# Four graph layers on one core: the edge weights are multiplied by the directions on ScalarE instead of VectorE

### What is the reference?

```python
f_s, f_v = _lin(s_in, v_in, W1_s, W1_v, node_attr)      # fields of the nodes, gated by node_attr
h = silu(edge_scalars @ fcW1 * c1)
w = h @ fcW2 * c2                                        # 192 weights of an edge
wA, wB, wC, wD = w[:, :64], w[:, 64:128], w[:, 128:160], w[:, 160:192]
xs, xv = f_s[edge_src], f_v[edge_src]
y0, y1 = edge_attr[:, :1], edge_attr[:, 1:4]             # the directions: 1 + 3 numbers of an edge
outA = wA * xs * y0
outD = wD * einsum('eud,ed->eu', xv, y1) * INV3
outB = wB[:, :, None] * xs[:, :, None] * y1[:, None, :]
outC = wC[:, :, None] * xv * y0[:, :, None]
agg = segment_sum(concat(outA, outD, outB, outC), edge_dst)
...
x = layernorm(x + cos * sc + sin * conv)
```

### What was edited?

The two VectorE products that make `wy` go. ScalarE makes `wy` in eight scaled copies (2 tiles, 4 directions, 96 columns each), between its copies of the two totals. The gated directions are written in layer 0, one pair ahead, into the table of fields `meta_all` (which grows from 24 to 32 columns), and layers 1 and 2 take them from the rows that are loaded anyway. The three columns per tile of the destination move from 18 to `DST_AT`.

```diff
-MW = 24
+MW = 32
+SRC_AT, Y_AT, DST_AT = 14, 18, 26
...
+                    if within(q, 1, NPAIR + 1):
+                        k1, t1 = back(k, turn, 1)
+                        act.wait_ge(w_ready, edge_count(l, q - 1))
+                        if l == 0:
+                            act.wait_ge(y_ready, edge_count(l, q - 1))
+                        else:
+                            act.wait_ge(meta_in[k1], slot_count(l, k1, t1) * 16)
+                        wait(act, msg_ready, edge_count(l, q - 3))
+                        alone(act, passed["act"])
+                        y_at = Y_AT if G == 1 else 6
+                        for t in range(2):
+                            for h in range(4):
+                                w_at = t * 192 + (96 if h else 0)
+                                last = nc.scalar.activation(wy[:, k1 % 2, t, h, :], bank[2][:, w_at:w_at + 96], ACT.Copy,
+                                                            scale=meta[:, k1, y_at + 4 * t + h:y_at + 4 * t + h + 1])
+                        last.then_inc(wy_ready, 1)
...
+                    def gate_directions(ahead):
+                        ka, ta = back(k, turn, -ahead)
...
+                        dve.wait_ge(gathered[ka], slot_count(l, ka, ta) * 32)
...
+                        nc.vector.tensor_copy(meta[:, ka, SRC_AT:SRC_AT + 2], xg[:, ka % XGR, 0:2])
+                        nc.vector.tensor_copy(meta[:, ka, SRC_AT + 2:SRC_AT + 4], xg[:, ka % XGR, 2 * XW - 4:2 * XW - 2]).then_inc(src_attr, 1)
...
+                        nc.vector.tensor_tensor(meta[:, ka, Y_AT:Y_AT + 8].rearrange("p (t c) -> p t c", t=2),
+                                                meta[:, ka, 6:14].rearrange("p (t c) -> p t c", t=2),
+                                                of_src.to_broadcast([P, 2, 4]), ALU.mult).then_inc(y_ready, 1)
...
+                        nc.vector.tensor_copy(meta_all[:, bass.ds(pair, 1), SRC_AT:Y_AT + 8].rearrange("p o c -> p (o c)"),
+                                              meta[:, ka, SRC_AT:Y_AT + 8])
...
-                        nc.vector.tensor_tensor(yv[:, k2], sh, of_src.to_broadcast([P, 2, 4]), ALU.mult)\
-                            .then_inc(y_ready, 1)
...
-                    dve.wait_ge(w_ready, edge_count(l, q))
-                    wt = bank[2][:, 0:384].rearrange("p (t c) -> p t c", t=2)
-                    nc.vector.tensor_tensor(wy[:, k2, :, 0, :], wt[:, :, 0:96], y[:, :, 0:1].to_broadcast([P, 2, 96]), ALU.mult)
-                    nc.vector.tensor_tensor(wy[:, k2, :, 1:4, :],
-                                            wt[:, :, None, 96:192].to_broadcast([P, 2, 3, 96]),
-                                            y[:, :, 1:4, None].to_broadcast([P, 2, 3, 96]), ALU.mult).then_inc(wy_ready, 1)
+                    if l == 0 and isinstance(q, int) and q == 0:
+                        gate_directions(0)
+                    if l == 0 and within(q, 0, NPAIR - 1):
+                        gate_directions(1)
```

More of the change, by code:

```diff
@@ L239, in build @@
         xT = nT[:, :, 0:3 * P]
-        yv = sb("yv", [P, 2, 2, 4])
         msg = sb("msg", [P, 2, 2, 4, MF])
@@ L1017, in totals @@
                             nc.scalar.activation(of_extra[:, t:t + 1], tb[t][:, 0:1], ACT.Copy,
-                                                 scale=meta[:, kk, 18 + 3 * t:19 + 3 * t]).then_inc(extra_gated, 1)
+                                                 scale=meta[:, kk, DST_AT + 3 * t:DST_AT + 1 + 3 * t]).then_inc(extra_gated, 1)
                             act.wait_ge(extra_gated, 2 * q - (7 - t))
@@ L1025, in totals @@
                                 last = nc.scalar.activation(to[:, slot, t, 2 + g * F:2 + (g + 1) * F], tb[t][:, g * F:(g + 1) * F],
-                                                            ACT.Copy, scale=meta[:, kk, 19 + 3 * t + g:20 + 3 * t + g])
+                                                            ACT.Copy, scale=meta[:, kk, DST_AT + 1 + 3 * t + g:DST_AT + 2 + 3 * t + g])
                         last.then_inc(tot_out[t], 1)
@@ L1306, in running_sums @@
                         last.then_inc(scanned, 1)
+                    def gate_directions(ahead):
+                        ka, ta = back(k, turn, -ahead)
+                        pair = q + ahead if isinstance(q, int) else dve.snap(q + ahead)
+                        dve.wait_ge(meta_in[ka], slot_count(l, ka, ta) * 16)
+                        dve.wait_ge(gathered[ka], slot_count(l, ka, ta) * 32)
+                        alone(dve, passed["dve"])
+                        nc.vector.tensor_copy(meta[:, ka, SRC_AT:SRC_AT + 2], xg[:, ka % XGR, 0:2])
+                        nc.vector.tensor_copy(meta[:, ka, SRC_AT + 2:SRC_AT + 4], xg[:, ka % XGR, 2 * XW - 4:2 * XW - 2]).then_inc(src_attr, 1)
+                        dve.wait_ge(src_attr, edge_count(l, q + ahead))
+                        of_src = meta[:, ka, SRC_AT:SRC_AT + 4].rearrange("p (t c) -> p t c", t=2)[:, :, 0:1]
+                        nc.vector.tensor_tensor(meta[:, ka, Y_AT:Y_AT + 8].rearrange("p (t c) -> p t c", t=2),
+                                                meta[:, ka, 6:14].rearrange("p (t c) -> p t c", t=2),
+                                                of_src.to_broadcast([P, 2, 4]), ALU.mult).then_inc(y_ready, 1)
+                        dve.wait_ge(y_ready, edge_count(l, q + ahead))
+                        alone(dve, passed["dve"])
+                        nc.vector.tensor_copy(meta_all[:, bass.ds(pair, 1), SRC_AT:Y_AT + 8].rearrange("p o c -> p (o c)"),
+                                              meta[:, ka, SRC_AT:Y_AT + 8])
                     if within(q, 2, NPAIR + 2):
@@ L1311, in edge_vectors @@
                         return
[L1312 to L1324, removed]
-                        nc.vector.tensor_tensor(yv[:, k2], sh, of_src.to_broadcast([P, 2, 4]), ALU.mult)\
-                            .then_inc(y_ready, 1)
[L1327 to L1331, removed]
-                    dve.wait_ge(w_ready, edge_count(l, q))
-                    wt = bank[2][:, 0:384].rearrange("p (t c) -> p t c", t=2)
-                    nc.vector.tensor_tensor(wy[:, k2, :, 0, :], wt[:, :, 0:96], y[:, :, 0:1].to_broadcast([P, 2, 96]), ALU.mult)
-                    nc.vector.tensor_tensor(wy[:, k2, :, 1:4, :],
-                                            wt[:, :, None, 96:192].to_broadcast([P, 2, 3, 96]),
-                                            y[:, :, 1:4, None].to_broadcast([P, 2, 3, 96]), ALU.mult).then_inc(wy_ready, 1)
+                    if l == 0 and isinstance(q, int) and q == 0:
+                        gate_directions(0)
+                    if l == 0 and within(q, 0, NPAIR - 1):
+                        gate_directions(1)
+                    if G == 2:
+                        dve.wait_ge(meta_in[k], slot_count(l, k, turn) * 16)
+                    wait(dve, msg_ready, edge_count(l, q - 1))
                     if G == 1:
@@ L1510, in then @@
                         dve.wait_ge(count_chain, done[0])
-                    per_tile = meta_all[:, :, 18:24].rearrange("p q (t c) -> p q t c", t=2)
+                    per_tile = meta_all[:, :, DST_AT:DST_AT + 6].rearrange("p q (t c) -> p q t c", t=2)
                     a_dst, c_dst, s_dst = (dst_marks[:, :, :, c] for c in range(3))
```

### Where does the old version spend its time?

The page is one execution under the profiler, slowest core; times in us unless marked ns, Lnnn a source line. Parts: engine busy times, 40 slices in busy tenths (PEclk is TensorE's granted clock), DMA queues, the critical chain, the costliest instruction groups (busy, mean ns, idle before and its releaser), DMA issues. The chain is left out here.

```text
span 3620.8 us, 88460 instructions
## 1 busy us (share of the span) xinstructions
PE 3061.1 (85%) x21186; PEld 2645.3 (73%) x21186; DVE 3138.7 (87%) x10696; ACT 1839.2 (51%) x4838; POOL 2356.0 (65%) x2641
## 2 busy tenths in 40 slices
PE   2788887666669999999979999899979999978887
PEld 1666666555658888877767777777768888877776
DVE  3799997888879999888879999888879999967887
ACT  0122222566633333377753443477755555548888
POOL 1577776888867777777757777720037777757776
PEclk9899999889889999999999999999999999989999
DMA  8622223777732222599942222599942222237776
GB/s 348 221 54 60 62 64 99 234 255 251 254 91 49 55 57 60 163 315 303 301 129 51 57 59 61 160 321 299 299 122 48 55 58 59 61 116 259 258 258 226
DMA packets 424039, 565.80 MB, mean 156 GB/s; under 512 B 218798, under 2 KB 242380, under 8 KB 420486
## 3 DMA queue, kind: packets, MB, share of 16 engines
q1 hardware_dynamic: 295142, 315.59, 29.5%
q0 software_dynamic: 81680, 114.98, 11.9%
q10 hardware_dynamic: 47088, 133.90, 9.4%
HBM read 349.68 MB, written 233.74 MB: 161 GB/s over the span
## 5 line engine op out<-in xcount | busy, mean ns | idle before, releaser
L1304 DVE TENSOR_TENSOR_SCAN arena<-wide,arena,bank 128x256 f32<-128x256 f32 (+1 forms) x1164 | 781.0, 725 | 21.7 <-PE bank L832 21.7
L581 POOL DMA_INDIRECT xg<-x_after,meta_all x588 | 568.9, 967 | 315.2 <-issue 165.2
L1101 ACT ACTIVATE arena<-arena,shift,rstd 128x160 f32<-128x160 f32 x1600 | 697.4, 508 | 65.5 <-DVE shift L1383 63.2
L590 POOL DMA_INDIRECT aggregates<-arena,meta_all x392 | 396.3, 1011 | 196.2 <-issue 135.0
L1457 DVE BATCH_NORM_STATS2 stats<-arena 128x6 f32<-128x160 f32 x1600 | 453.2, 314 | 40.6 <-DVE arena L1450 7.2
L590 POOL DMA_INDIRECT aggregates<-wide,meta_all x392 | 394.0, 1005 | 119.5 <-issue 97.5
L1075 ACT ACTIVATE nT<-bank 128x640 f32<-128x640 f32 x400 | 280.0, 700 | 245.6 <-PE bank L942 168.8
L874 PEld LDWEIGHTS bank<-weights,nT 128*128 128x128 f32 x1764 | 225.4, 194 | 231.4 <-issue 230.6
L942 PEld LDWEIGHTS bank<-sc_cols,nT 128*128 128x128 f32 x2400 | 326.4, 202 | 86.4 <-issue 86.4
L832 PE MATMUL bank<-ident,msg 128*128 128x128 f32 x2352 | 332.0, 278 | 33.8 <-DVE arena L1304 20.0
L851 PE MATMUL bank<-w,arena 128*128 128x98 f32 (+1 forms) x1568 | 329.7, 292 | 4.6 <-ACT arena L1025 3.4
(11 more groups left out here) (180 smaller groups left out, 7108.9 us busy)
## 6 DMA issues: line engine op xcount, KB each, us to landing
arena<-aggregates SPq DMA_DIRECT2D x400, 324.0 KB
x_after<-arena ACTq DMA_DIRECT2D x300, 320.0 KB
arena<-x_after SPq DMA_DIRECT2D x300, 320.0 KB
aggregates<-arena ACTq DMA_DIRECT2D x25, 1296.0 KB, 14.9
arena<-nodes SPq DMA_DIRECT2D x100, 320.0 KB
out<-arena SPq DMA_DIRECT2D x100, 320.0 KB
xg<-x_after,meta_all POOLq DMA_INDIRECT x588
wide<-run_flags SPq DMA_DIRECT2D x7, 896.0 KB, 11.8
```

Of the source, the lines that this page charges most:

```text
L581: gp.indirect_dma_start(xg[:, q % XGR, 4 + t * F:4 + (t + 1) * F], None, xtab[l], at).then_inc(gathered[q % RING], 16)
L590: gp.indirect_dma_start(agg, at, rows, None, bounds_check=NP - 1, oob_is_err=False).then_inc(spread[p % RING], 16)
L1101: last = nc.scalar.activation(row, row, ACT.Identity, bias=shift[:, kk, t:t + 1], scale=rstd[:, kk, t:t + 1])
L1304: last = nc.vector.tensor_tensor_scan(aggT[:, slot, c, :], flags_all[:, bass.ds(row, 2 * P)], turned_msg, before, ALU.mult, ALU.add)
```

### How long did it take before?

| what | value |
|---|---|
| median of 3 runs | 3624.14 us (3621.56 to 3624.34) |
| profiled execution, its own time | 3622.61 us |
| span of the profile | 3620.8 us |
| PE busy | 3061.1 us (85%) |
| DVE busy | 3138.7 us (87%) |
| ACT busy | 1839.2 us (51%) |
| POOL busy | 2356.0 us (65%) |
| mean granted TensorE clock | 0.964 |

### What was predicted before the run?

VectorE was taken to bound layers 1 to 3; relieved, other engines set the pace. Gains of 33, 19 and 6 us in layers 1 to 3, together 58, less fill and drain losses, gave 50: 3574 us, range 3545 to 3618.

### What happened to the run time?

The kernel now needs 1.7% less time.

The kernel after the change takes 3560.84 us (median of 4 runs, 3559.57 to 3562.78), the kernel before 3624.24 us (4 runs). The ratio is 0.9827, 95% interval 0.9813 to 0.9842: 63.4 us less. The profiled execution of after took 3561.85 us; its span is 3560.1 us, against 3620.8 us before.

A forecast was written before the change was run, and what follows sets the result against it.

The forecast's parts named there:

- Layer 0 gains nothing: Layer 0 edge stage: GpSimd's 278 indirect DMAs, 275.5 us plus 0.30 us issue each, fill all 360 us, so no gain.
- GpSimd's floor of 4.3 us in layers 1 and 2: Edge stages of layers 1 and 2: GpSimd's 3.33 indirect DMAs a pair, about 0.99 us plus 0.30 issue each, allow 4.3 us.
- ScalarE would hold layer 2 at 4.45 us: Layer 2 edge stage: ScalarE, 4.0 us a pair plus some 0.4 us waits on TensorE, sets about 4.45 us; gain 19 us.
- Layer 3 would go to 5.35 us by ScalarE: Layer 3 edge stage: from 5.41 us a pair to 5.35, ScalarE at 4.9 us before some 0.4 us waits; gain 6 us.
- The sum for GpSimd, 5.17 us: Layer 3 edge stage: GpSimd's floor from 4 indirect DMAs a pair, about 0.99 us plus 0.30 us issue each.
- 8 us lost where stages fill and drain: Ends of the edge stages: filling and draining lose some of the 58 us summed over layers, leaving a forecast gain of 50.
- The slower rival: ScalarE's copies do not overlap, 2.7 us a pair; layer 2 at 4.9 us, layer 3 at 5.7, total 3645 us; chance 0.10.

### Why was the prediction right, and where its terms were not?

The forecast was 50 us less, 3574 us; it came to 63.4 us less, 3560.84 us. The main cause is as forecast: before, VectorE set the pace of the edge stages of layers 1 and 2 (291 of 300 us busy, 4.64 us a pair), and the change took two products from it (0.75 and 0.36 us a pair) and a small gating product (0.14): in layer 1 it was busy 4.50 us a pair before and 3.43 after, as forecast. The pace then fell to the next engines, 4.28 us a pair, which gave 34.8 and 35.3 us. Layers 0 and 3 gave 2.9 and minus 4.8 us. With the copies on ScalarE in layers 1 and 2 alone, the kernel took 3566.87 us, 58 us under the kernel before as timed beside it.

**Layer 0 gains nothing: right.** GpSimd's four indirect DMAs a pair filled 360 of 360 us before and after (278 DMAs, 275.5 us, and 0.305 us of issue each). With one of the four left out, layer 0 fell from 5.19 to 4.19 us a pair in the kernel after, and only to 5.11 in the kernel before: VectorE stood just behind. What the forecast did not see is that the new gating, written ahead into the table, costs VectorE more: with layer 0's products put back on it as well as layer 3's, the kernel took 8 us longer than with layer 3's alone.

**GpSimd's floor of 4.3 us in layers 1 and 2: the number right, its make-up not.** The average is 4.28 us, but it is a mean of three paces. While GpSimd's lead in gathers lasts, TensorE sets 4.09 us in layer 1 and 3.98 in layer 2; then GpSimd sets 4.3; the last 14 pairs take 5.1 us, where ScalarE waits for one of 32 places that the scatters have not freed (14.3 us in layer 1). With half of the scatters of these layers left out, both kept 4.09 and 3.98 us to the end, TensorE busy 300 of 300 us; with 38 places instead of 32 the kernel took 3546.14 us.

**ScalarE would hold layer 2 at 4.45 us: mis-sized.** The forecast had ScalarE busy 4.0 us a pair, eight copies of 2.0 to 2.3 us among it, and 0.4 us of waits. The copies took 1.96 us, and ScalarE was busy 3.69 us. Where GpSimd does not hold it (half of the scatters left out), layer 2 runs at 3.98 us, with TensorE 100% and ScalarE 93% busy, so 0.29 us of waits. This term cost 16 us of the forecast gain (0.17 us over 98 pairs).

**Layer 3 would go to 5.35 us by ScalarE: the wrong engine, and a cost missed.** It went from 5.42 to 5.47 us. The sum for GpSimd, 5.17 us, took gathers at their length of before, 0.98 us. After the change they last 1.11 us, and two gathers, two scatters of 1.01 and four issues of 0.305 make 5.46 us. They are longer because they now start in the middle of a VectorE product that reads both inputs from SBUF: one that started 0.07 us after the start of such a product lasted 1.47 us. With one input of those products moved to PSUM a gather started at the same point lasted 0.99 us, the mean gather 1.03 us, and the kernel took 3550.68 us. Before the change the mean gather of layer 3 took 0.975 us: at VectorE's slower beat one gather of a pair started within 0.03 us of such a product's start, the other ahead of one, and neither was held up. ScalarE was not the bound: with one scatter left out layer 3 ran at 5.08 us and TensorE was 99% busy. But it is near: with the eight copies cut into sixteen, 1.22 us more of ScalarE's time, layer 3 took 6.28 us.

**8 us lost where stages fill and drain: the number met, but not shown to be more than luck.** Outside the stages' first and last messages the profile after is 7.5 us longer, 1 to 2 us in each of the five stretches there. These are single profiles: with layer 3's products put back on VectorE the same stretches were 4.9 us longer than before, with those of layers 0 and 3 put back 1.7 us shorter. What makes them longer was not tested.

**The slower rival** asked for copies that do not overlap, 0.34 us each. They came every 0.225 us (356 ns each, overlapping). Cutting them in two took ScalarE's copies beyond that rival's 2.7 us a pair, to 3.18 us, and the kernel to 3772.98 us.

By layer, then: forecast 0, 33, 19 and 6 us less 8; measured 2.9, 34.8, 35.3 and minus 4.8 less 7.5. The total was nearer than its terms, as layer 2 and layer 3 missed in opposite directions.

### What carries over to other kernels?

Work taken from a full engine gains only down to the next engine of that stage: reckon the floor of each engine for each stage by itself, an issuing engine's pauses between DMAs included, and expect nothing where another is already full. Move as much as reaches that floor and no more: two of eight copies were enough in layer 3 (3533.3 us), where all eight gained nothing. When the pace changes, look again at what had been in step by chance: where indirect DMAs start against another engine's instructions, and rings of places that were emptied in time at the slower pace.

### What did the runs show of the hardware that was not expected?

A VectorE product with two SBUF inputs holds up a gather that starts while it runs; one with an SBUF and a PSUM input does not. In all traces together, 475 gathers started more than 0.04 us after the start of such a product (0.35 to 0.68 us long) and more than 0.14 us before its end: all of them ended 0.82 to 0.87 us after its end, wherever in it they had started. In layer 3 after the change these took 1.00 to 1.50 us, where a gather that meets no such product takes 0.94 to 0.99. With the products reading a PSUM bank, 64 gathers that started as far inside them took 0.96 to 0.99 us. A gather that started within 0.03 us of the product's start, as 90 did in the kernel before, was not held up (0.99 us); there the product took 0.40 us instead of 0.36. And where the gather came first, by 0.17 us, neither it (0.96 us) nor VectorE's sum of the totals (0.48 us) was longer. The Trainium skill, page "SBUF — State Buffer", section "Who interferes with whom", says that a VectorE instruction with two SBUF inputs contends with a GpSimd instruction that reads SBUF; the traces agree, and show it for the gather of an indirect DMA. Scatters took 1.01 to 1.02 us in the mean of every stage, but next to none started inside such a product: the ten that did, in nine traces, took 1.09 to 1.16 us and ended 0.86 to 0.88 us after it, so they were held up too.

A scaled copy from PSUM on ScalarE costs less than its row says: 356 ns long, but one every 0.225 us at 96 columns and every 0.185 us at 48. That is 0.84 ns a column and about 0.14 us fixed, an estimate from the two. The Trainium skill, page "Perfetto Trace Analysis", section "Optimizing Scalar/DVE Operations", gives about 51 ns of data-access overhead for ScalarE on PSUM and says that the profiled latency is longer than the time that the engine is busy, as a part of it overlaps with the next instruction. The second agrees; what is fixed in these copies, whatever it is made of, is nearly three times the first.
